# Whole probability-value products in odd steps, projections in even steps, and rotated rows added by VectorE

**Profiler page.** One profiled execution on the slowest core, in us unless ns is written; L12 is line 12 of the kernel. 1 busy time (PEld: TensorE's weight loads), 2 busy tenths in 40 slices (PEclk: granted clock), 3 DMA queues, 4 the chain that ended last, 5 costly groups with the idle time before them and its releaser, 6 DMA issues.

```text
span 448.8 us, 8813 instructions
## 1 busy us (share of the span) xinstructions
PE 406.9 (91%) x3268; PEld 136.6 (30%) x3268; DVE 353.4 (79%) x388; ACT 315.0 (70%) x617; POOL 208.4 (46%) x335
## 2 busy tenths in 40 slices
PE   4758699999999999999999999999999999999984
PEld 3323123222323232322323232323232233322323
DVE  4757687969698896969797998879796969999304
ACT  1220078859886796769886888768875988899980
POOL 8974544527345634727444634654462734100100
PEclk9955869999999998999999999999999999999996
DMA  5060024004521163103621172104520341112211
GB/s 173 12 140 1 17 68 114 28 0 122 136 72 33 38 172 100 53 24 110 128 74 28 54 180 76 53 28 130 127 75 3 111 123 54 50 51 58 77 47 41
DMA packets 37119, 33.43 MB, mean 74 GB/s; under 512 B 9876, under 2 KB 30612, under 8 KB 36948
## 3 DMA queue, kind: packets, MB, share of 16 engines
q1 hardware_dynamic: 36212, 32.08, 25.6%
q10 hardware_dynamic: 864, 0.79, 0.8%
HBM read 8.74 MB, written 10.48 MB: 43 GB/s over the span
## 4 chain that ended last, share of the span: by engine, by line
PE 48%; DVE 18%; issue 9%; SPq 7%; POOL 6%; DMA 6%; ACT 5%; POOLq 0%
PE ps_pv L519 17%; DVE neg_max L782 13%; PE ps_exp L509 10%; PE ps_max L497 6%; SPq L266 5%; DMA den<-pv_spill 5%; ACT probs L661 4%; PE ps_max L452 3%; PE ps_max L434 2%; PE ps_max L439 2%; PE ps_max L443 2%; PE ps_max L447 2%; DVE stats L730 1%; PE ps_exp L428 1%; PE ps_exp L467 1%
## 5 line engine op out<-in xcount | busy, mean ns | idle before, releaser
L782 DVE TENSOR_REDUCE neg_max<-ps_max 128x2 f32<-128x1024 f32 x256 | 297.3, 1217 | 16.6 <-PE ps_max L497 15.6
L661 ACT ACTIVATE probs<-ps_exp 128x512 f32<-128x512 f32 x512 | 272.0, 601 | 47.2 <-PE ps_exp L509 43.8
L509 PE MATMUL ps_exp<-q_stack,k_stack 64*128 64x512 bf16 x512 | 159.7, 388 | 6.9 <-ACT probs L661 5.5
L519 PE MATMUL ps_pv<-probs,vals 128*32 128x256 f32 (+1 forms) x1792 | 158.2, 426 | 0.1
L497 PE MATMUL ps_max<-k_stack,q_stack 64*128 64x512 bf16 x512 | 147.2, 396 | 11.3 <-DVE neg_max L782 9.5
L509 PEld LDWEIGHTS ps_exp<-q_stack,k_stack 64*128 64x128 bf16 x512 | 35.9, 94 | 120.4 <-ACT probs L661 86.3
L519 PEld LDWEIGHTS ps_pv<-probs,vals 128*32 128x32 f32 x1792 | 35.6, 108 | 83.7 <-issue 60.8
L887 POOL TENSOR_TENSOR max_cols<-neg_max,zeros 128x16 bf16<-128x16 f32 x32 | 7.0, 219 | 114.0 <-DVE neg_max L782 114.0
L497 PEld LDWEIGHTS ps_max<-k_stack,q_stack 64*128 64x128 bf16 x512 | 27.1, 94 | 29.3 <-DVE neg_max L782 23.5
L950 POOL TENSOR_TENSOR attnT<-num,rden 128x512 f32<-128x512 f32 x7 | 8.9, 1273 | 40.3 <-DMA rden<-rden_spill 40.3
L767 DVE RECIPROCAL rden_c<-den 128x64 f32<-128x64 f32 (+1 forms) x8 | 4.4, 551 | 27.6 <-DMA den<-pv_spill 27.6
(11 more groups left out here) (105 smaller groups left out, 342.5 us busy)
## 6 DMA issues: line engine op xcount, KB each, us to landing
pv_spill<-pv SPq DMA_DIRECT2D x31, 256.0 KB, 2.0
k_stack<-parts SPq DMA_DIRECT2D x48, 128.0 KB, 2.7
q_stack<-parts SPq DMA_DIRECT2D x42, 128.0 KB, 2.6
x_in<-x_dram SPq DMA_DIRECT2D x8, 256.0 KB, 3.7
out_dram<-y SPq DMA_DIRECT2D x8, 256.0 KB, 2.3
num<-pv_spill SPq DMA_DIRECT2D x7, 256.0 KB
rden<-rden_spill SPq DMA_DIRECT2D x7, 256.0 KB
q_stack<-max_rows SPq DMA_DIRECT2D x32, 32.0 KB, 1.9
```

Source lines behind the costliest of these rows:

```text
L509: mm(act_bank("exp", t, g)[:, :], k_stack[b % 2][at, pair, kt * P:(kt + 1) * P], q_stack[b % 2][at, pair, :], start=True, stop=True).then_ ...
L519: last_mm = mm(ps_pv[VW * j:VW * (j + 1), columns], vals[b % 2][:, kt, HPU * u + j, :], probs[:, 2 * kt + j // 2, j % 2, columns], start=k ...
L661: activation(probs[:, t % STEPS, g, :], act_bank("exp", t, g)[:, :], ACT.Exp, scale=SCALE).then_inc(act_taken, 1)
L782: vec.tensor_reduce(neg_max[unit % 2][:, :, c // T, c % T], dve_banks("scores", m)[:, :, :], AX_X, ALU.max, negate=True).then_inc(dve_take ...
```

**Timings so far.**

| | before |
|---|---|
| three runs, us | 446.76, 445.16, 447.61 (median 446.76) |
| the profiled execution | 450.58 us, span 448.8 us, mean granted clock 0.948 |
| TensorE products (PE) busy | 406.9 us, 91% |
| weight loads (PEld) busy | 136.6 us, 30% |
| VectorE (DVE) busy | 353.4 us, 79% |
| ScalarE (ACT) busy | 315.0 us, 70% |
| GpSimd (POOL) busy | 208.4 us, 46% |
| DMA | 33.43 MB, mean 74 GB/s |

**Computes.**

```python
x = L0_attn_x                      # (8, 512, 128): batches, tokens, channels
xn = layernorm(x)
ct_q = xn @ Wd_q_w + Wd_q_b        # 128 -> 64
query = heads(ct_q @ Wu_q_w + Wu_q_b) + heads(rope(ct_q @ Wq_r_w + Wq_r_b))   # 16 heads of 8
ct_kv = xn @ Wd_kv_w + Wd_kv_b
key = heads(ct_kv @ Wu_k_w + Wu_k_b) + heads(rope(xn @ Wk_r_w + Wk_r_b))
value = heads(ct_kv @ Wu_v_w + Wu_v_b)
attn = softmax(query @ key.T / 12)
x + (attn @ value) @ Wo_w + Wo_b \
  + sigmoid(mix_r(xn) @ W_r.T) * (square(relu(mix_k(xn) @ W_k.T)) @ W_v.T)
```

**Modification.** The product of exponentials and values is no longer halved: in each odd step, between the two exponential scores, one key tile is multiplied for all 512 queries. The scores for the maximum come after the second exponential score in odd steps and before it in even steps, with the order of the two row halves swapped between them. The projections stand at even steps, and keys and queries are projected in steps and banks of their own. For batches after the first the rotated rows no longer pass through the selection matrix: VectorE multiplies by cosine and sine, small DMAs bring the sine rows beside the cosine rows, GpSimd adds them, two more DMAs spread the sums over the channels, and VectorE adds them, with the bias, to keys and queries as it takes them from PSUM. The preparation of the second batch starts ten steps earlier. At the start the stacks are no longer set to zero by GpSimd; DMAs write the rows that nothing else fills.

```diff
@@ -24,7 +24,7 @@
-FIRST = -18
+FIRST = -28
...
@@ -47,17 +48,20 @@
-B_DOWN, B_TURN, B_UV, MU_R, MU_K, OMU_R, OMU_K = range(7)
+B_DOWN, B_TURN, B_Q, B_UV, B_K, R_NONE, R_Q, R_FREE, R_K, MU_R, MU_K, OMU_R, OMU_K = range(13)
+TURN, BIAS_Q, BIAS_UV, BIAS_K = range(4)
 DCH = S * H // P
 AT = {
-    "load_x": -60, "stats": -49, "aggregate": -48, "rstd": -48, "xn": -46, "xT": -43, "turn": -42, "qk": -40,
-    "split": -38, "stack": -31, "zero": -30, "mix_r": -28, "vals": -26, "mix_k": -22, "ffn_r": -23,
-    "residual": -20, "ffn_k": -17, "square": -16, "ffn_v": -12, "base": -10,
-    "gather": 38, "invert": 41, "spread": 44, "normalise": 47, "out": 50, "store": 51,
+    "load_x": -68, "stats": -59, "aggregate": -58, "rstd": -58, "xn": -56, "xT": -52, "turn": -46, "swap": -45,
+    "sum": -42, "rot": -41, "k": -38, "split_k": -37, "rest_k": -35, "q": -34, "split_q": -33, "rest_q": -31,
+    "stack": -31, "zero": -25, "mix_r": -28, "vals": -26, "ffn_r": -22, "mix_k": -21, "ffn_k": -16, "square": -15,
+    "residual": -13, "ffn_v": -10, "base": -6,
+    "gather": 38, "invert": 41, "spread": 44, "normalise": 47, "out": 56, "store": 57,
 }
+STACK_ORDER = (0, 1, 4, 2, 3, 5)
...
@@ -75,15 +79,15 @@
-DVE_JOBS = ("turn", "qk", "ffn_v", "out")
+DVE_JOBS = ("turn", "k", "q", "ffn_v", "out")
 def turns():
     act, dve = {}, {}
-    for job in ("fold_q", "fold_kv", "rows", "xT", "vals", "ffn_r", "ffn_k"):
+    for job in ("fold_q", "fold_kv", "xT", "vals", "ffn_r", "ffn_k"):
         act[job, 0] = len(act)
-    for job in ("bias", "turn", "qk", "row"):
+    for job in ("bias", "turn", "k", "q", "row"):
...
@@ -278,8 +288,27 @@
+            def swap(n):
+                sp.wait_ge(dve_taken, DVE_TURN["turn", n] + 1)
+                if n == 1:
+                    sp.wait_ge(rot_cleared, 1)
+                else:
+                    sp.wait_ge(rotated_ready, n - 1)
+                for at in (0, HALF):
+                    sp.dma_start(swapped[at:at + ROT, :], turned[at + SWAP:at + SWAP + ROT, :]
+                                 ).then_inc(swap_landed, DMA)
+            def spread_rotated(n):
+                sp.wait_ge(rotated_ready, n)
+                if n == 1:
+                    sp.wait_ge(rot_cleared, 1)
+                else:
+                    sp.wait_ge(dve_taken, DVE_TURN["q", n - 1] + 1)
+                for i in range(2):
+                    sp.dma_start(rot[0:P:PAIRS, i, :], rotated[HALF * i:HALF * i + ROT, :]).then_inc(rot_landed, DMA)
             def clear_max(n):
-                sp.dma_start(stack_rows(q_stack[n % 2], MAX_ROW), zeros_dram).then_inc(stack_cleared, DMA)
+                sp.dma_start(stack_rows(q_stack[n % 2], MAX_ROW), zeros_dram).then_inc(stack_cleared[n % 2], DMA)
...
@@ -363,10 +398,12 @@
+            for i in range(2):
+                sp.dma_start(stack_rows(k_stack[i], MAX_ROW), ones_dram).then_inc(rows_in[i], DMA)
+                for to in (k_stack, q_stack):
+                    sp.dma_start(stack_rows(to[i], MAX_ROW + 1), zeros_dram).then_inc(rows_in[i], DMA)
+                clear_max(i)
             sp.dma_start(w_tail[:, :, :], w_tail_dram).then_inc(w_tail_in, DMA)
-            for i in range(2):
-                sp.wait_ge(stacks_filled, i + 1)
-                sp.dma_start(stack_rows(k_stack[i], MAX_ROW), ones_dram).then_inc(ones_in, DMA)
...
@@ -434,18 +465,26 @@
-            def qk_begin(n):
-                dve_free("qk", n)
-                mm(dve_banks("qk", n)[:, 0, :], folded[:, F_K, :], xT[:, 1:1 + S], start=True, stop=False)
-            def qk_end(n):
-                banks = dve_banks("qk", n)
-                mm(banks[:, 1, :], folded[:, F_Q, :], xT[:, 1:1 + S], start=True, stop=False)
-                pe.wait_ge(dve_taken, DVE_TURN["turn", n] + 1)
+            def keys(n):
+                dve_free("k", n)
+                mm(dve_banks("k", n)[:, 0, :], folded[:, F_K, :], xT[:, 1:1 + S],
+                   start=True, stop=True).then_inc(dve_ready, 1)
+            def queries(n):
+                dve_free("q", n)
+                mm(dve_banks("q", n)[:, 0, :], folded[:, F_Q, :], xT[:, 1:1 + S],
+                   start=True, stop=True).then_inc(dve_ready, 1)
+            def first_keys_queries():
+                banks = [dve_banks(name, 0)[:, 0, :] for name in "kq"]
+                for name, bank, block in (("k", banks[0], F_K), ("q", banks[1], F_Q)):
+                    dve_free(name, 0)
+                    mm(bank, folded[:, block, :], xT[:, 1:1 + S], start=True, stop=False)
+                pe.wait_ge(dve_taken, DVE_TURN["turn", 0] + 1)
                 for g in range(2):
                     at = head_rows(g)
-                    last_mm = mm(banks[:, g, :], w_fold[at, SELECT, :], turned[at, :], start=False, stop=True)
-                last_mm.then_inc(dve_ready, 1)
+                    mm(banks[g], w_fold[at, SELECT, :], turned[at, :], start=False,
+                       stop=True).then_inc(dve_ready, 1)
...
@@ -483,16 +522,17 @@
-            def scores_for_max(m):
+            def scores_for_max(m, order):
                 b, r = divmod(m, SPB)
                 if r == 0:
                     for name in "kq":
                         pe.wait_ge(stacked[name], len(Q_PART) * DMA * (b + 1))
-                    if b >= 2:
-                        pe.wait_ge(stack_cleared, DMA * (b - 1))
+                    pe.wait_ge(stack_cleared[b % 2], DMA * (b // 2 + 1))
+                    if b < 2:
+                        pe.wait_ge(rows_in[b], 3 * DMA)
                 dve_free("scores", m)
                 pair, qt = r // T, r % T
-                for g in (1, 0):
+                for g in order:
...
@@ -509,34 +549,34 @@
-            def probs_values(unit, kt, columns):
+            def probs_values(unit, kt):
                 b, u = divmod(unit, UNITS)
-                if columns.start == 0:
-                    pe.wait_ge(act_taken, ACT_TURN["exp", STEPS * unit + 2 * kt + 1, 1] + 1)
-                    if kt == 0 and unit > 0:
-                        pe.wait_ge(pv_taken, unit)
+                pe.wait_ge(act_taken, ACT_TURN["exp", STEPS * unit + 2 * kt + 1, 1] + 1)
+                if kt == 0 and unit > 0:
+                    pe.wait_ge(pv_taken, unit)
                 for j in range(HPU):
-                    last_mm = mm(ps_pv[VW * j:VW * (j + 1), columns], vals[b % 2][:, kt, HPU * u + j, :],
-                                 probs[:, 2 * kt + j // 2, j % 2, columns],
-                                 start=kt == 0 and columns.start == 0, stop=kt == T - 1)
-                if columns.stop == S:
-                    last_mm.then_inc(pv_done, 1)
+                    last_mm = mm(ps_pv[VW * j:VW * (j + 1), :], vals[b % 2][:, kt, HPU * u + j, :],
+                                 probs[:, 2 * kt + j // 2, j % 2, :], start=kt == 0, stop=kt == T - 1)
+                last_mm.then_inc(pv_done, 1)
             def step(t):
+                m = t + LEAD if 0 <= t + LEAD < ALL else None
                 if t >= 0:
                     scores_for_exp(t, 0)
-                n = due("qk", t - 1)
-                if n is not None:
-                    qk_end(n)
-                if 0 <= t + LEAD < ALL:
-                    scores_for_max(t + LEAD)
-                if t >= 0:
-                    scores_for_exp(t, 1)
-                kt, part = divmod((t - 3) % STEPS, 2)
-                if t >= 3 and kt < T - 1:
-                    probs_values((t - 3) // STEPS, kt, COLUMNS[part])
-                elif t >= 3 and part == 0:
-                    probs_values((t - 3) // STEPS, kt, slice(0, S))
+                if t % 2 == 1:
+                    if t > STEPS and t % STEPS == 1:
+                        probs_values(t // STEPS - 1, T - 1)
+                    elif t > 1:
+                        probs_values(t // STEPS, (t % STEPS - 3) // 2)
+                    if t >= 0:
+                        scores_for_exp(t, 1)
+                    if m is not None:
+                        scores_for_max(m, (0, 1))
+                else:
+                    if m is not None:
+                        scores_for_max(m, (1, 0))
+                    if t >= 0:
+                        scores_for_exp(t, 1)
...
@@ -568,14 +611,11 @@
-            fold_bias_rows()
             fold_biases()
             transpose_x(0)
             pe.wait_ge(act_taken, ACT_TURN["fold_kv", 0] + 1)
             turn(0)
-            qk_begin(0)
-            pe.wait_ge(act_taken, ACT_TURN["rows", 0] + 1)
-            qk_end(0)
+            first_keys_queries()
...
@@ -742,14 +774,24 @@
-                vec.scalar_tensor_tensor(turned[:, :], dve_banks("turn", n)[:, 0, :], b_fold[:, 0:1], trig[:, :],
+                if n > 1:
+                    dve.wait_ge(rotated_ready, n - 1)
+                vec.scalar_tensor_tensor(turned[:, :], dve_banks("turn", n)[:, 0, :], b_fold[:, TURN:TURN + 1], trig[:, :],
                                          ALU.add, ALU.mult).then_inc(dve_taken, 1)
-            def take_qk(n):
```

(126 more changed lines are left out.)

**Outcome.** New time over old: 1.085, so slower.

The changed kernel takes 484.68 us (median of four runs, 484.29 to 485.10) where the kernel before took 446.92 us in the same comparison: 1.085 times as long, 95% interval 1.081 to 1.088. The forecast was 424 us, faster.

What follows compares the result with a forecast made beforehand. TensorE was taken to set the pace, with VectorE and ScalarE close behind. Projection pairs (9 times 0.2 us) plus selection products (1.1 us) save 3 us a batch; with better overlap, 22 to 26 us over nearly eight batches: 424 us, range 411 to 439.

Steps and rivals of the forecast that it cites:

- the pairs with a projection gain 0.2 us each: In the nine or so pairs of a batch holding a projection, TensorE's shorter work saves 9 times 0.2 us.
- plain pairs gain nothing: Pairs of steps without a projection stay as long, bound by VectorE's two reductions (2.24 us) and ScalarE's four exponentials.
- The prediction's 2.0 us for TensorE's own work in a plain pair: In two plain steps TensorE would need about 2.0 us instead of 2.22, through whole products and fewer switches.
- The rival named beforehand: Whole product starves ScalarE and VectorE every odd step: 0.1 us lost in 128 pairs, about 456 us; slower had chance 0.09.
- The start was rightly held small: At the start, less clearing by GpSimd against earlier second-batch preparation: counted as nothing, give or take 4 us.

**Why the prediction was wrong.**

- **The main cause.** In the new order TensorE waits for PSUM banks that VectorE and ScalarE have not yet emptied, and the larger part is the wait for VectorE's two double banks. The order costs 52.9 us: with the old order put back (halved products, and the maximum scores between the two exponential scores of every step) and all else as changed the kernel takes 431.8 us instead of 484.7, and with the new order put into the kernel before that takes 485.7 us instead of 447.7. The change is slower through its order, not through the rotated rows. Whether the whole product or the place of the maximum scores matters more, no run tells.
- **The step that failed: "the pairs with a projection gain 0.2 us each".** It counted TensorE's work and took it that the projection follows at once. Five products of a batch (for the rotation, keys, queries, the third feed-forward product and the output) are taken from PSUM by VectorE and share its two double banks with the maximum scores. With a whole product of 1 us in every second step, the maximum scores of two steps stand 0.44 us apart and fill both double banks, and the product behind them waits for a reduction that has hardly begun: 0.9 to 1.0 us, five times a batch. A pair with such a product took 4.3 to 4.4 us, and with the old order put back 3.0 to 3.7. With the five products one step later, where 2 us lie between them and the older maximum scores, three of the five pairs took about 3.5 us (the other two 4.0) and the kernel 461.9 us, 22.8 us less. With reductions over half the keys the same waits fell to 0.4 us, and a batch from 54.4 to 51.6 us.
- **The step "plain pairs gain nothing".** They lost: 2.39 us instead of 2.22. They were held to be bound by VectorE's 2.24 us, but a reduction of half the length left them at 2.39. What binds them is a ring through ScalarE's three banks: the score behind the whole product comes late, its exponential takes 0.60 us, and the score before the next whole product needs that bank. With exponentials of half the queries (0.38 us) and the products one step later the pair fell to 2.17 us. Pairs that hold a transposition of the maxima and nothing else, three a batch, took 2.88 us, and with the old order 2.45; with the shorter exponentials they fell to 2.63. The prediction's 2.0 us for TensorE's own work in a plain pair was reached in none of the runs with the new order; the whole product itself took 0.99 us to the next score, where the prediction had 1.04.
- **How the 52.9 us divide.** In the fifth batch, pair by pair (each from the first exponential score of its even step to that of the next pair), the changed kernel takes 54.4 us and the one with the old order put back 46.7. Of these 7.7 us, 5.4 lie in the five pairs with a product for VectorE (21.7 and 16.4 us), 1.3 in the three pairs that hold a transposition alone, and 1.1 in the other eight. Moving the five products takes back 22.8 us of the whole; two of them then stand in a pair with a transposition, and those pairs take 4.0 us. The other 30 us stay with the order; shorter exponentials take back 10.9 of them, and how the rest divides between the ring and VectorE's banks is not settled.
- **The rival named beforehand** was the right one in kind: that the whole product starves ScalarE and VectorE in every odd step. It was priced at a tenth of a microsecond a pair; the cost was about 0.4 us in the mean of 128 pairs (52.9 / 128), and most of it lay in the five pairs with a product for VectorE. Its 456 us do not follow from its own terms either: 0.1 us in 128 pairs is 12.8 us, which makes 459.6 us from the 446.8 of the kernel before, and nothing is named for the difference. Slower got 9 chances in 100. Bank counts and the distance between a bank's uses were in the program; they were weighed for a plain pair alone, and not with the projection that the change itself puts into the even steps.
- **What was right.** The rest of the change gains 15 to 16 us (431.8 us, ratio 0.967 to the kernel before, with the old order), of which the missing selection products are 7 times 1.08, 7.6 us. No run shows where the remainder comes from; it would fit a wait that is gone: before, VectorE waited 10.8 us in four batches for the keys and queries that were made as one block, and with separate products and the old order 1.6 us in eight takes. The start was rightly held small: the first exponential score comes at 54.9 us instead of 56.3.
- **Reading idle time.** The Trainium skill, "Perfetto Trace Analysis", Optimization Strategy, says that the same gap repeated on the engine that should be saturated can mean that there is not enough PSUM for the next tile. The trace agrees: the changed kernel's third feed-forward product waits 0.98 us in every batch but the first, until VectorE releases a bank.

**What to carry to other kernels.**

When work on a saturated engine is merged into longer pieces, lay out the new program with each consumer's banks: for every write, the distance back to the last write of the same bank must exceed the consumer's time plus the time it takes to start (for ScalarE here 0.60 us and 0.42 us). The halved product costs TensorE 0.15 us more per pair here (twice 0.57 us to the next score instead of 0.99 us), but with the old order, which spreads the work evenly, the kernel was 52.9 us faster. When a change has parts, price each by itself: here one part gained 15 us and was hidden by another.

**What the runs showed of the hardware.**

Without the large clears on GpSimd some small VectorE instructions at the start became much shorter. In the timeline of the kernel before, a 128x128 instruction of VectorE lasts until the clear that started just before it is over:

```profile
12.03 3.51 POOL L996 MEMSET k_stack<- 128x4096 bf16 x1
...
12.37 3.25 DVE L827 TENSOR_SCALAR bv_wide<-w_fold,b_fold 128x128 f32<-128x128 f32 x1
```

Two more VectorE instructions of the kernel before, of 2.25 us each, start at 16.84 and 16.90 and end at 19.09 and 19.15, just after the next clear (19.07); in the changed kernel the same two take 0.16 and 0.22 us. There the instruction above, beside which the last clear runs for only 0.08 us more, takes 0.29 us:

```profile
11.23 0.95 POOL L1051 MEMSET rot<- 128x1024 f32 x1
...
12.10 0.29 DVE L872 TENSOR_SCALAR bv_wide<-w_fold,b_fold 128x128 f32<-128x128 f32 x1
```

The Trainium skill, "SBUF — State Buffer", Who interferes with whom, says that such an instruction, in the modes that use the pair of ports which VectorE shares with GpSimd, can block fully while GpSimd holds that pair. The rows of the kernel before agree: the instruction ends at 15.62 us, just after the clear at 15.54. That the ports are the reason is the page's account; the traces show only the times.
